# Row maxima of an attention layer as pairs of 64-row matmuls, in an order of their own among the score matmuls

## The chip, the cores and the metric

One Trainium2 chip, one of its cores. The metric is device time in microseconds (us) for one launch of the whole layer, as the median of several runs.

## What is computed

A transformer layer over 4 sequences of 1024 tokens, 128 wide: attention with 16 heads of 8 dimensions and a softmax over all keys, a projection with residual and layer norm, and then eight experts of which each token takes two, again with a layer norm. The change touches the attention alone:

```python
q = split_heads(_tlin(x, w_q, s_q, b_q))
k = split_heads(_tlin(x, w_k, s_k, b_k))
v = split_heads(_tlin(x, w_v, s_v, b_v))
scores = jnp.einsum('bhqd,bhkd->bhqk', q, k) / jnp.sqrt(jnp.float32(HEAD))
attn = jax.nn.softmax(scores, axis=-1)
ctx = jnp.einsum('bhqk,bhkd->bhqd', attn, v)
```

The numbers are float32. The kernel cuts each element of q and k into three bf16 parts, so one score is a sum over 3 x 3 products of parts times 8 dimensions: 72 rows of a bf16 matmul. The softmax subtracts the maximum of each row of scores before it takes exponentials.

## The kernel before

The attention goes by **units**: one unit is a group of 4 heads for one half (512) of the queries of a sequence, 32 units in all, four to a "macro" `m` (`uu` is the unit in the macro, `u` its number). A unit runs through eight **key steps** `kt` of 128 keys. In each key step TensorE does

- four score matmuls (`scores`, L419), one per head: 75 rows (72 rows of products and three that subtract the row maximum), 128 keys by 512 queries, into `score_ps`, a ring of three PSUM banks. ScalarE takes the exponential of each (L694) into `probs`, and a score matmul waits until the exponential three scores back is done;
- one **weighting** (`weigh`, L428): four float32 matmuls that multiply the exponentials of the key step before by the values and add to `acc`. Each gives nine columns, on a column tile of its own of the array. It waits for the exponential of the last head of the key step before, and in the first key step of a unit's own values also for `ctx_ready`, the copy that ScalarE makes of the finished `acc` of the unit before (`keep_context`, L653), which is queued on ScalarE behind the four exponentials of that key step;
- four **max blocks** (`max_block`, L406) of units that come later: 72 rows, 128 queries by 512 keys, into `block_ps`, another ring of three banks. VectorE takes the maximum of each block (L777), and a block waits until the maximum three blocks back is done.

The order on TensorE is written out by hand in `macro`: a plan (`block_plan`) gives the blocks of each key step. Key steps 0 to 3 do the second half of the blocks of the next unit, key steps 4 to 7 the first half of the unit after that. The first unit has five blocks in a key step (`first_plan`). Where the layer's later work (the "tile" of 128 tokens that is through with attention: transposes, projection, router, ranks) needs TensorE, its matmuls stand in fixed places of the key steps, most of them after the fourth score; the ranks (`epi_ranks`, L460 and L461) stand in key step 1 and wait for GpSimd, which waits for VectorE's routing in key step 0.

The rows of q and k come from DRAM (`q_dram`, `k_dram`) by DMAs that SyncE issues: `load_rows` has one for q and three for k per unit. At the start SyncE also stores the parts of q and k to DRAM in chunks (`store_chunk`, L289), and GpSimd cuts later chunks into parts (L1203 to L1209), each after an earlier chunk's store has landed. The maximum of a whole unit is joined on VectorE, cut by GpSimd (`cut_max`, L1215), transposed by TensorE (L413), and brought into the rows by one more DMA (`load_max`, L309).

Of the kernel before, what the change touches and what calls it, by code (L numbers as in the profile page):

```python
# [5 lines left out]
F32 = mybir.dt.float32  # L6
BF16 = mybir.dt.bfloat16
# [6 lines left out]
P = 128  # L14
# [24 lines left out]
RING = 3  # L39
REGION = T + P  # L40
# [27 lines left out]
def build(nc, x, xT, wqT, wkT, wvT, woT, s_q, s_k, s_v, s_o, b_q, b_k, b_v, b_o,  # L68
          Wr, br, W1, W2, W3, b1, b2, b3, out):
    with ExitStack() as ctx:  # L70
# [31 lines left out]
        k_rows = [k_mem[n][0:KROWS, :, :] for n in range(2)] + [k_more[0:KROWS, n, :, :] for n in range(2)]  # L102
        block_max = sb("block_max", [P, 2, 2, 16])
# [47 lines left out]
        def floats(t):  # L151
# [20 lines left out]
        xT_s = sb("xT_s", [P, 2, P])  # L172
        y_s = sb("y_s", [P, Y_SLOTS, HID])
        y_t = sb("y_t", [P, 2, HID])
# [25 lines left out]
            proj_done vproj_done v_kept qk_kept top_parts dve_parts pool_parts stored0 stored1 rows_ready0 rows_ready1 rows_ready2 rows_ready3 v_ready0 v_ready1 max_ready max_done maxT_ready max_steps max_rows  # L200
# [13 lines left out]
        v_ready = [s[f"v_ready{k}"] for k in range(2)]  # L214
        y_loaded = [s[f"y_loaded{k}"] for k in range(OUTS)]
# [7 lines left out]
        ROWS_DMAS = 1 + PARTS  # L223
# [7 lines left out]
        PER_KT = MAX_BLOCKS // KT  # L231
        block_plan = [[(1 if kt < KT // 2 else 2, (kt * PER_KT + n + MAX_BLOCKS // 2) % MAX_BLOCKS) for n in range(PER_KT)]
                      for kt in range(KT)]
        first_plan = [[(1 + n // MAX_BLOCKS, n % MAX_BLOCKS) for n in range(AHEAD_FIRST + 5 * kt, AHEAD_FIRST + 5 * kt + 5)]
                      for kt in range(KT)]
# [25 lines left out]
        def _(sp):  # L261
# [33 lines left out]
            def load_rows(m, uu):  # L295

                b, half, heads = m // 2, m % 2, slice(uu * GH, (uu + 1) * GH)
                sp.dma_start(q_rows[uu][0:ROWS, :],
                             q_dram[bass.ds(b, 1), :, :, bass.ds(half, 1), heads, :].rearrange("b i d n h q -> (b i d n) (h q)").unsqueeze(1)
                             .to_broadcast([PARTS * D, PARTS, GH * HALF])).then_inc(rows_ready[uu], 16)  # L300
                for i in range(PARTS):
                    sp.dma_start(k_rows[uu][i * PARTS * D:(i + 1) * PARTS * D, :, :].rearrange("r h t -> r (h t)"),
                                 k_dram[bass.ds(b, 1), :, :, heads, :].rearrange("b d j h t -> (b d j) (h t)")
                                 ).then_inc(rows_ready[uu], 16)

# [12 lines left out]
            for c in range(4, FIRST_CHUNKS):  # L318
                store_chunk(c)
                if c < 6:  # L320
                    at = c - 2
                    sp.dma_start(k_rows[at][ROWS:KROWS, :, :], k_rows[0][ROWS:KROWS, :, :]).then_inc(rows_ready[at], 16)
                    load_rows(0, at)
            load_max(0, 0)

            def macro(m, rows):
                for uu in range(4):
# [5 lines left out]
                    if rows:  # L333
# [3 lines left out]
                        load_rows(m + 1, uu)  # L337
                    if (m, uu) == (0, 2):
# [61 lines left out]
        def _(pe):  # L400
            def max_block(u, slot, i):
# [5 lines left out]
                                 k_rows[slot][0:ROWS, h, n * HALF:(n + 1) * HALF],  # L407
                                 start=True, stop=True).then_inc(s["max_ready"], 1)
# [93 lines left out]
            for i in range(AHEAD_FIRST):  # L502
                max_block(1, 1, i)

            def macro(m, epi, first, last, opening=False):
                for uu in range(4):
# [3 lines left out]
                    plan = first_plan if u == 0 else block_plan  # L510

                    def max_blocks(which):
                        for ahead, i in which:
                            if not (last and uu + ahead > 3):
                                max_block(u + ahead, (uu + ahead) % 4, i)

                    for kt in range(KT):
# [3 lines left out]
                        max_blocks(plan[kt][:1])  # L521
# [3 lines left out]
                        max_blocks(plan[kt][1:2])  # L525
# [820 lines left out]
```

## Time and profile before

| | us |
|---|---|
| median of three runs (1074.36 to 1078.25) | 1075.73 |
| the profiled execution | 1075.79 |
| its span | 1074.2 |
| attention, from about 57 to about 824 | 767 |
| one unit in the steady part (two weightings eight key steps apart) | 24.24 |

A row of the timeline has the start, the duration, the engine (PE is TensorE, PEld its loads of weights, DVE VectorE, ACT ScalarE, POOL GpSimd, SPq SyncE's issues), the line and the operation, what it writes and reads, the shape, and in square brackets how long the engine sat idle before and who ended that. The matmuls of a stream overlap, so the time that one costs is the distance from its start to the start of the next, not its duration.

### The profile page before, as it was taken

The numbers are of one execution on the slowest core, as the hardware profiler recorded it, in microseconds if no ns is written. First come the engines' busy times: TensorE is split into PE (matmuls) and PEld (weight loads), VectorE is DVE, ScalarE is ACT, GpSimd is POOL, SyncE is SP. The second block draws the span as 40 slices with busy tenths as digits, with TensorE's granted clock in tenths as the row PEclk, the third lists the DMA queues.
The fourth block names the chain that finished last, engine by engine and source line by source line (L and its number), as shares of the span: only waits on it lengthen the run. The fifth ranks groups of instructions, "written<-read, shape, count | busy, mean of one in ns | idle before, by whom it ended". The sixth has DMA issues, their size and how long they took to land.

```text
span 1074.2 us, 20615 instructions
## 1 busy us (share of the span) xinstructions
PE 1019.1 (95%) x6383; PEld 468.0 (44%) x6383; DVE 863.5 (80%) x2145; ACT 729.8 (68%) x1595; POOL 453.8 (42%) x1134
## 2 busy tenths in 40 slices
PE   7899999999999999999999999999999999999970
PEld 4222223333333333333333333333323999999970
DVE  4899888888888888888888888888863776776656
ACT  4057777777777777777777777777789555556534
POOL 8423333333433444433433344433334666643334
PEclk9679999999999999999999999999999999999995
DMA  6612261141115221111111222121014444454426
GB/s 185 180 31 64 72 167 35 45 117 39 40 39 138 59 53 39 44 40 40 39 40 39 54 53 45 42 42 39 7 30 135 159 149 163 152 183 162 159 93 228
DMA packets 56934, 92.38 MB, mean 86 GB/s; under 512 B 12422, under 2 KB 33542, under 8 KB 54518
## 3 DMA queue, kind: packets, MB, share of 16 engines
q1 hardware_dynamic: 50524, 80.68, 27.1%
q0 software_dynamic: 4720, 9.99, 2.9%
q8 instruction: 53, 0.87, 0.3%
q10 hardware_dynamic: 1584, 0.41, 0.2%
q14 instruction: 53, 0.43, 0.1%
HBM read 48.68 MB, written 18.37 MB: 62 GB/s over the span
## 4 chain that ended last, share of the span: by engine, by line
PE 74%; DVE 11%; SPq 4%; POOL 4%; issue 3%; DMA 2%; ACT 2%; ACTq 0%; POOLq 0%; DVEq 0%
PE acc L428 21%; PE score_ps L419 20%; PE block_ps L406 18%; DVE block_max L777 6%; PE score_ps L567 5%; POOL onehot L1142 2%; PE acc L577 2%; PE block_ps L577 2%; PE block_ps L567 1%; SPq L377 1%; PE misc L436 1%; SPq L379 1%; DVE probs L1007 1%; SPq L376 1%; ACT probs L694 1%
## 5 line engine op out<-in xcount | busy, mean ns | idle before, releaser
L777 DVE TENSOR_REDUCE block_max<-block_ps 128x1 f32<-128x512 f32 x1024 | 654.8, 681 | 88.3 <-PE block_ps L406 82.6
L694 ACT ACTIVATE probs<-score_ps 128x512 f32<-128x512 f32 x1024 | 556.4, 604 | 196.2 <-PE score_ps L419 190.7
L428 PE MATMUL acc<-probs,v_grp 128*9 128x512 f32 x2048 | 268.6, 596 | 0.1
L406 PE MATMUL block_ps<-k_mem,q_mem 72*128 72x512 bf16 x512 | 202.9, 399 | 2.9 <-DVE v_last L758 1.4
L419 PE MATMUL score_ps<-q_mem,k_mem 75*128 75x512 bf16 x512 | 197.3, 385 | 0.0
L406 PE MATMUL block_ps<-spare,q_mem 72*128 72x512 bf16 x512 | 194.4, 380 | 0.0
L419 PE MATMUL score_ps<-q_mem,spare 75*128 75x512 bf16 x512 | 192.9, 382 | 1.4 <-ACT probs L694 0.6
L419 PEld LDWEIGHTS score_ps<-q_mem,spare 75*128 75x128 bf16 x512 | 49.5, 97 | 149.0 <-ACT probs L694 116.7
L419 PEld LDWEIGHTS score_ps<-q_mem,k_mem 75*128 75x128 bf16 x512 | 50.2, 98 | 138.5 <-ACT probs L694 103.8
L1305 POOL DMA_INDIRECT y_disp<-y_s,dest_s x71 | 69.4, 978 | 93.4 <-DVE y_s L1020 86.2
L567 PE MATMUL score_ps<-xT_s,k_mem 128*128 128x128 f32 x760 | 98.1, 277 | 3.0 <-issue 2.3
L567 PEld LDWEIGHTS score_ps<-xT_s,k_mem 128*128 128x128 f32 x760 | 90.4, 192 | 5.8 <-issue 4.6
L709 ACT ACTIVATE probs<-score_ps,k_mem 128x128 f32<-128x128 f32 x192 | 54.9, 369 | 53.9 <-PE score_ps L567 53.9
L406 PEld LDWEIGHTS block_ps<-k_mem,q_mem 72*128 72x128 bf16 x512 | 51.4, 101 | 77.0 <-DVE block_max L777 41.1
L1188 POOL DMA_INDIRECT x_disp<-xrow,pos_u x64 | 66.4, 1038 | 28.3 <-POOL pos_u L1180 18.5
L406 PEld LDWEIGHTS block_ps<-spare,q_mem 72*128 72x128 bf16 x512 | 51.0, 100 | 59.9 <-DVE block_max L777 25.6
L1139 POOL CAST top_f<-top_i 128x2 f32<-128x2 uint32 x32 | 5.9, 186 | 165.0 <-DVE top_i L838 165.0
L428 PEld LDWEIGHTS acc<-probs,v_grp 128*9 128x9 f32 x2048 | 30.4, 88 | 91.8 <-ACT probs L694 74.6
L1121 POOL TENSOR_SCALAR rstd<-mv 128x1 f32<-128x1 f32 x32 | 8.0, 249 | 101.4 <-DVE mv L821 101.1
L704 ACT COPY k_mem<-w 128x512 f32 x71 | 45.0, 634 | 0.5 <-issue 0.3
L1007 DVE SCALAR_TENSOR_TENSOR probs<-block_ps,k_mem,probs 128x128 f32<-128x128 f32 x96 | 27.0, 344 | 20.3 <-ACT probs L709 19.9
L1007 DVE SCALAR_TENSOR_TENSOR probs<-score_ps,k_mem,probs 128x128 f32<-128x128 f32 x96 | 27.1, 345 | 19.6 <-ACT probs L709 19.6
(180 smaller groups left out, 1103.0 us busy)
## 6 DMA issues: line engine op xcount, KB each, us to landing
k_mem<-wb SPq DMA_DIRECT2D x48, 324.0 KB
q_mem<-q_dram SPq DMA_DIRECT2D x32, 288.0 KB
k_mem<-k_dram SPq DMA_DIRECT2D x48, 192.0 KB
spare<-k_dram SPq DMA_DIRECT2D x48, 192.0 KB
x_s<-x_disp SPq DMA_DIRECT2D x71, 65.0 KB
spare<-y_disp SPq DMA_DIRECT2D x8, 512.0 KB, 6.7
q_mem<-wb SPq DMA_DIRECT2D x12, 324.0 KB
x_all<-wb SPq DMA_DIRECT2D x11, 324.0 KB
```

What stands on the lines that cost most here:

```text
L406: nc.tensor.matmul(block_ps[:, (u * MAX_BLOCKS + i) % RING, :], q_rows[slot][0:ROWS, q:q + P], k_rows[slot][0:ROWS, h, n * HALF:(n + 1) * ...
L419: nc.tensor.matmul(score_ps[:, n % RING, :], k_rows[slot][:, h, kt * P:(kt + 1) * P], q_rows[slot][:, h * HALF:(h + 1) * HALF], start=True ...
L428: ins = nc.tensor.matmul(acc[32 * h:32 * h + VW, :], v_grp[slot][:, kt, h, :], probs[:, kt % 2, h, :], start=(kt == 0), stop=(kt == KT - 1 ...
L567: ins = nc.tensor.matmul(ffn_up[k % 2][n][:, c * P:(c + 1) * P], w, xT_s[:, k % 2, :], start=True, stop=True)
L577: ins = nc.tensor.matmul(yp[k % 2], hid_s[:, k % 2, c, :], w3[:, bass.ds(e, 1), c, :].rearrange("p e o -> p (e o)"), start=(c == 0), stop= ...
L694: nc.scalar.activation(probs[:, kt % 2, h, :], score_ps[:, (n * GH + h) % RING, :], ACT.Exp, scale=SCALE).then_inc(s["exp_done"], 1)
L704: nc.scalar.copy(w1_s[:, slot, :].unsqueeze(1), w1[:, bass.ds(e, 1), :]).then_inc(s["w1_ready"], 1)
L709: nc.scalar.activation(gate_s[:, k % 2, c, :], ffn_up[k % 2][0][:, c * P:(c + 1) * P], ACT.Silu, bias=wb_s[k][:, DFF + c:DFF + c + 1]).the ...
L777: nc.vector.tensor_reduce(block_max[:, odd, i % 2, i // 2:i // 2 + 1], block_ps[:, (u * MAX_BLOCKS + i) % RING, :], AX.X, ALU.max).then_in ...
L1007: nc.vector.scalar_tensor_tensor(out=hid_s[:, k % 2, c, :], in0=ffn_up[k % 2][1][:, c * P:(c + 1) * P], scalar=wb_s[k][:, DFF + FC + c:DFF ...
L1188: nc.gpsimd.indirect_dma_start(out=x_disp[:, :], out_offset=bass.IndirectOffsetOnAxis(ap=pos_u[:, at + rr, k:k + 1], axis=0), in_=rows[:, ...
L1305: nc.gpsimd.indirect_dma_start(out=y_disp[:, :], out_offset=bass.IndirectOffsetOnAxis(ap=dest_s[:, k, 0:1], axis=0), in_=y_s[:, k, :], in_ ...
```

## The change

Max blocks go in pairs. A pair is the same 128 queries and 512 keys' half of two heads, the first or second head of the group with the third or fourth: the first matmul reads rows 0 to 63 of the unit's rows as before, the second rows 64 to 127 of two new tiles, `pair_q` and `pair_k`, which hold copies of the rows of the group's last two heads. So that a block fits in 64 rows, the product of the two smallest parts is left out of the maximum (it stays in the scores, whose rows are in another order now). The unit that is worked on ahead of everything (`u` = 0) keeps its single blocks for its own maxima.

The order in a key step becomes score, score, pair, weighting, score, pair, score. One wait stands ahead of a pair, for two free banks at once. `load_rows` issues seven DMAs in place of four, and `load_pair` five more per unit, after it on SyncE's queue. The experts' small tiles `xT_s`, `y_s` and `y_t`, used after the attention, move into `pair_k`.

```diff
-        ROWS_DMAS = 1 + PARTS
+        ROWS_DMAS, PAIR_DMAS = 7, 5
...
+            def load_pair(u):
+
+                m, uu, slot = u // 4, u % 4, u % 2
+                b, half, heads = m // 2, m % 2, slice(uu * GH + 2, (uu + 1) * GH)
+                for i, at, copies in ((slice(0, 2), 0, 3), (slice(2, 3), 48, 2)):
+                    rows = D * (i.stop - i.start)
+                    sp.dma_start(pair_q[LOW + at:LOW + at + rows * copies, slot, :],
...
+                for at, parts_of in ((0, slice(0, 3)), (24, slice(0, 3)), (48, slice(0, 2))):
...
                         load_rows(m + 1, uu)
+                    u = 4 * m + uu + 3
+                    if u < 4 * MACROS:
+                        if not rows:
+                            sp.wait_ge(s["score_ready"], (u - 2) * KT * GH)
+                        sp.wait_ge(s["max_ready"], (u - 1) * MAX_BLOCKS)
+                        load_pair(u)
...
+            def max_pair(u, slot, p):
+
+                at, h, n, q = u * MAX_BLOCKS + 2 * p, p // 8, p % 2, p // 2 % 4 * P
+                pe.wait_ge(s["max_done"], at + 2)
+                nc.tensor.matmul(block_ps[:, at % RING, :], q_rows[slot][0:LOW, h * HALF + q:h * HALF + q + P],
+                                 k_rows[slot][0:LOW, h, n * HALF:(n + 1) * HALF],
+                                 start=True, stop=True).then_inc(s["max_ready"], 1)
+                nc.tensor.matmul(block_ps[:, (at + 1) % RING, :], pair_q[LOW:P, u % 2, h * HALF + q:h * HALF + q + P],
+                                 pair_k[LOW:P, u % 2, h, n * HALF:(n + 1) * HALF],
                                  start=True, stop=True).then_inc(s["max_ready"], 1)
...
                     for kt in range(KT):
...
-                        max_blocks(plan[kt][:1])
                         if kt == 0:
                             pe.wait_ge(s["max_rows"], (u + 1) * 16)
                         scores(u, kt, 0, slot)
-                        max_blocks(plan[kt][1:2])
                         scores(u, kt, 1, slot)
-                        if kt == 1 and epi and not (first and uu == 0):
-                            epi_ranks(e - 1, (uu - 1) % 4, misc, e)
-                        max_blocks(plan[kt][2:3])
-                        scores(u, kt, 2, slot)
+                        max_pairs(plan[kt][:1])
                         if kt == 1:
                             pe.wait_ge(v_ready[uu % 2], groups_copied(m, uu))
-                        max_blocks(plan[kt][3:4])
                         if kt > 0:
                             weigh(u, kt - 1, uu % 2)
                         elif not (opening and uu == 0):
                             weigh(u - 1, KT - 1, (uu - 1) % 2)
-                        max_blocks(plan[kt][4:])
+                        scores(u, kt, 2, slot)
+                        if kt == 1 and epi and not (first and uu == 0):
+                            epi_ranks(e - 1, (uu - 1) % 4, misc, e)
+                        max_pairs(plan[kt][1:2])
                         scores(u, kt, 3, slot)
+                        max_pairs(plan[kt][2:])
```

TensorE's order in a steady unit, key steps 0 to 2, before (score, block, and in the weighting four rows of nine columns):

```order
L428 MATMUL acc<-probs,v_grp 9x512 x3
L419 MATMUL score_ps<-q_mem,k_mem 128x512 [waits exp_done]
L406 MATMUL block_ps<-spare,q_mem 128x512 [waits max_done]
L419 MATMUL score_ps<-q_mem,k_mem 128x512 [waits exp_done]
L406 MATMUL block_ps<-spare,q_mem 128x512 [waits max_done]
L419 MATMUL score_ps<-q_mem,k_mem 128x512 [waits exp_done]
L460 MATMUL misc<-chosen,before 128x8 [waits choose_steps]
L461 MATMUL misc<-chosen,ones 128x8
L406 MATMUL block_ps<-spare,q_mem 128x512 [waits max_done]
L419 MATMUL score_ps<-q_mem,k_mem 128x512 [waits exp_done]
L406 MATMUL block_ps<-spare,q_mem 128x512 [waits max_done,v_ready1]
L428 MATMUL acc<-probs,v_grp 9x512 [waits exp_done,ctx_ready]
```

The same place after (L460 and L463 are the two halves of a pair, L476 the scores, L485 the weighting, L517 and L518 the ranks):

```order
L485 MATMUL acc<-probs,v_grp 9x512 x3
L476 MATMUL score_ps<-q_mem,spare 128x512 [waits exp_done]
L460 MATMUL block_ps<-k_mem,q_mem 128x512 [waits max_done]
L463 MATMUL block_ps<-pair_k,pair_q 128x512
L476 MATMUL score_ps<-q_mem,spare 128x512 [waits exp_done] x3
L460 MATMUL block_ps<-k_mem,q_mem 128x512 [waits max_done]
L463 MATMUL block_ps<-pair_k,pair_q 128x512
L485 MATMUL acc<-probs,v_grp 9x512 [waits exp_done,ctx_ready,v_ready0]
L485 MATMUL acc<-probs,v_grp 9x512 x3
L476 MATMUL score_ps<-q_mem,k_mem 128x512 [waits exp_done]
L517 MATMUL misc<-chosen,before 128x8 [waits choose_steps]
L518 MATMUL misc<-chosen,ones 128x8
```

Between the fourth score of a key step and the next weighting there stood three scores and four blocks; now there stand two scores and a pair. The ranks, which stood ahead of the weighting, stand behind it.

SyncE's queue in one steady unit, before:

```order
L302 DMA k_mem<-k_dram 24x4096 x3
L309 DMA q_mem<-max_rows_s 3x16x128 [waits max_steps]
L298 DMA q_mem<-q_dram 72x1x2048 [waits score_ready]
L302 DMA k_mem<-k_dram 24x4096 x3
L309 DMA q_mem<-max_rows_s 3x16x128 [waits max_steps]
```

and after:

```order
L347 DMA q_mem<-max_rows_s 3x16x128 [waits max_steps]
L312 DMA q_mem<-q_dram 48x1x2048 [waits score_ready]
L316 DMA q_mem<-q_dram 16x1x2048
L316 DMA q_mem<-q_dram 8x2048
L325 DMA k_mem<-k_dram 24x4096 x2
L325 DMA k_mem<-k_dram 16x1x4096
L325 DMA k_mem<-k_dram 8x4096
L335 DMA pair_q<-q_dram 48x1x1024 [waits max_ready]
L335 DMA pair_q<-q_dram 16x1x1024
L340 DMA pair_k<-k_dram 24x2048 x2
L340 DMA pair_k<-k_dram 16x1x2048
```

Twelve issues stand now between two `load_max`, where four stood.

## Rows read from the trace of the kernel before

**Rows 1.** The page, busy time, share of the span and instructions of each engine.

```profile
PE 1019.1 (95%) x6383; PEld 468.0 (44%) x6383; DVE 863.5 (80%) x2145; ACT 729.8 (68%) x1595; POOL 453.8 (42%) x1134
```

**Rows 2.** Stretch 600 to 700: PE, PEld, DVE, ACT, POOL busy, granted clock, DMA.

```profile
600.00:700.00 100.00, 99.57 (x584) 32.58 (x581) 88.20 (x185) 75.10 (x154) 39.77 (x125) 1.00 0.19 44
```

**Rows 3.** Timeline of TensorE, steady units: weightings, and the block and score beside one.

```profile
597.36 1.04 PE L428 MATMUL acc<-probs,v_grp 128*9 128x512 f32 x8
...
618.77 1.05 PE L428 MATMUL acc<-probs,v_grp 128*9 128x512 f32 x8
...
621.29 0.38 PE L406 MATMUL block_ps<-k_mem,q_mem 72*128 72x512 bf16 x1
621.60 1.05 PE L428 MATMUL acc<-probs,v_grp 128*9 128x512 f32 x8
622.58 0.39 PE L419 MATMUL score_ps<-q_mem,spare 75*128 75x512 bf16 x1
```

**Rows 4.** Timeline of TensorE, key step 5: score, transpose of the maxima (48 columns), block.

```profile
607.59 0.39 PE L419 MATMUL score_ps<-q_mem,spare 75*128 75x512 bf16 x1
607.91 0.24 PE L413 MATMUL misc<-ident_b,max_cut 128*48 128x128 bf16 x1
608.08 0.39 PE L406 MATMUL block_ps<-k_mem,q_mem 72*128 72x512 bf16 x1
```

**Rows 5.** Timeline of TensorE from 606.66 to 606.70: a weighting's first round on four column tiles.

```profile
606.61 0.62 PE L428 MATMUL acc<-probs,v_grp 128*9 128x512 f32 x4
```

**Rows 6.** Timeline of all engines: a block, its maximum, the next weight load waiting for that.

```profile
604.99 0.38 PE L406 MATMUL block_ps<-k_mem,q_mem 72*128 72x512 bf16 x1
...
605.41 0.69 DVE L777 TENSOR_REDUCE block_max<-block_ps 128x1 f32<-128x512 f32 x1 [0.48 <-PE block_ps L406]
...
606.15 0.10 PEld L406 LDWEIGHTS block_ps<-k_mem,q_mem 72*128 72x128 bf16 x1 [0.19 <-DVE block_max L777]
```

**Rows 7.** VectorE: four maxima back to back (timeline), and all of 600 to 700 by group.

```profile
611.44 2.48 DVE L777 TENSOR_REDUCE block_max<-block_ps 128x1 f32<-128x512 f32 x4 [0.26 <-PE block_ps L406]
```

```profile
L777 DVE TENSOR_REDUCE block_max<-block_ps 128x1 f32<-128x512 f32 x134 | 86.3, 680 | 12.6 <-PE block_ps L406 11.6
```

**Rows 8.** Timeline of all engines, last two units, where no blocks are left.

```profile
797.83 0.39 PE L419 MATMUL score_ps<-q_mem,spare 75*128 75x512 bf16 x1
...
798.90 0.10 PEld L419 LDWEIGHTS score_ps<-q_mem,spare 75*128 75x128 bf16 x1 [0.53 <-ACT probs L694]
...
807.76 0.60 ACT L694 ACTIVATE probs<-score_ps 128x512 f32<-128x512 f32 x1 [0.32 <-PE score_ps L419]
...
808.26 0.58 ACT L653 COPY spare<-acc 128x512 f32<-128x512 f32 x1
...
808.91 0.15 PEld L428 LDWEIGHTS acc<-probs,v_grp 128*9 128x9 f32 x8 [0.40 <-issue]
```

**Rows 9.** Timeline of all engines: the score ahead of the ranks, the ranks' weight load.

```profile
302.48 0.38 PE L419 MATMUL score_ps<-q_mem,spare 75*128 75x512 bf16 x1
...
302.96 0.10 PEld L460 LDWEIGHTS misc<-chosen,before 128*128 128x128 bf16 x1 [0.60 <-POOL chosen L1144]
```

**Rows 10.** SyncE's issues of one unit's rows, steady part.

```profile
614.05 0.82 SPq L298 DMA_DIRECT2D q_mem<-q_dram  x1
614.90 1.62 SPq L302 DMA_DIRECT2D spare<-k_dram  x3
```

**Rows 11.** The start: a chunk's store, a later chunk's split, the maxima cut, the first score.

```profile
33.47 2.19 SPq L289 DMA_DIRECT2D k_dram<-parts  x3
```

```profile
43.45 0.61 POOL L1203 CAST parts<-wb 128x512 bf16<-128x512 f32 x1 [2.79 <-DMA k_dram<-parts]
...
51.31 0.20 POOL L1215 CAST max_cut<-row_max 128x16 bf16<-128x16 f32 x1 [3.38 <-DVE row_max L783]
```

```profile
57.43 0.63 PE L419 MATMUL score_ps<-q_mem,k_mem 75*128 75x512 bf16 x1
```

More of the change, by code:

```diff
@@ L39 @@
 RING = 3
+PAIRS = MAX_BLOCKS // 2
+LOW = 64
 REGION = T + P
@@ L214, in build @@
         v_ready = [s[f"v_ready{k}"] for k in range(2)]
+        pair_rows = [s[f"pair_rows{k}"] for k in range(2)]
         y_loaded = [s[f"y_loaded{k}"] for k in range(OUTS)]
@@ L301, in load_rows @@
[L301 to L304 removed]
+                sp.dma_start(q_rows[uu][0:48, :],
+                             q_dram[bass.ds(b, 1), 0:2, :, bass.ds(half, 1), heads, :].rearrange("b i d n h q -> (b i d n) (h q)").unsqueeze(1)
+                             .to_broadcast([2 * D, PARTS, GH * HALF])).then_inc(rows_ready[uu], 16)
@@ new lines, in load_q, with load_k @@
+                for at, copies in ((48, 2), (LOW, 1)):
+                    sp.dma_start(q_rows[uu][at:at + copies * D, :],
+                                 q_dram[bass.ds(b, 1), 2:3, :, bass.ds(half, 1), heads, :].rearrange("b i d n h q -> (b i d n) (h q)").unsqueeze(1)
+                                 .to_broadcast([D, copies, GH * HALF])).then_inc(rows_ready[uu], 16)
+            def load_k(m, uu):
+                b, heads = m // 2, slice(uu * GH, (uu + 1) * GH)
+                for at, parts_of in ((0, slice(0, 3)), (24, slice(0, 3)), (48, slice(0, 2)), (LOW, slice(2, 3))):
+                    rows = D * (parts_of.stop - parts_of.start)
+                    sp.dma_start(k_rows[uu][at:at + rows, :, :].rearrange("r h t -> r (h t)"),
+                                 k_dram[b, :, parts_of, heads, :].rearrange("d j h t -> d j (h t)")
+                                 ).then_inc(rows_ready[uu], 16)
@@ L501, in _ @@
             pe.wait_ge(rows_ready[1], ROWS_DMAS * 16)
-            for i in range(AHEAD_FIRST):
-                max_block(1, 1, i)
+            pe.wait_ge(pair_rows[1], pair_loads(1))
+            for p in range(AHEAD_FIRST // 2):
+                max_pair(1, 1, p)
             def macro(m, epi, first, last, opening=False):
@@ L509, in macro, with max_pairs @@
                     e = 4 * (m - LAG) + uu
-                    plan = first_plan if u == 0 else block_plan
-                    def max_blocks(which):
-                        for ahead, i in which:
+                    plan = first_pairs if u == 0 else pair_plan
+                    def max_pairs(which):
+                        for ahead, p in which:
                             if not (last and uu + ahead > 3):
-                                max_block(u + ahead, (uu + ahead) % 4, i)
+                                max_pair(u + ahead, (uu + ahead) % 4, p)
                     for kt in range(KT):
@@ L877, in run @@
                     for kt in range(KT):
-                        for n, (ahead, i) in enumerate((first_plan if u == 0 else block_plan)[kt]):
+                        pairs = (first_pairs if u == 0 else pair_plan)[kt]
+                        for n in range(2 * len(pairs)):
+                            ahead, p = pairs[n // 2]
                             if not (last and uu + ahead > 3):
-                                max_of_block(u + ahead, i, (uu + ahead) % 2)
+                                max_of_block(u + ahead, 2 * p + n % 2, (uu + ahead) % 2)
                             between(kt, n, uu, u, e, has_next, epi, first, m)
```

45 lines of the change are left out of this document (30 added, 15 removed).

## The prediction

> **What bounds the kernel now.** I read the page's busy shares first: TensorE 95%, VectorE 80%, ScalarE 68% [rows 1]. Shares are averages, so next the stretches: in a steady 100 us of attention TensorE is busy 99.57, VectorE 88.20 and ScalarE 75.10, at a granted clock of 1.00, the 2.4 GHz level [rows 2]. The timeline shows what the 99.57 is. A key step without tile work lasts from one weighting to the next, 621.60 - 618.77 = 2.83 us [rows 3]: 0.98 from the weighting to the next score, 0.31 from the last block to the weighting, and (2.83 - 0.98 - 0.31) / 7 = 0.22 for each of the other seven starts. Nothing there waits; TensorE's own work is the bound, and VectorE is close behind: it waits 12.6 us in 100 [rows 7], so it would need 24.24 x 0.874 = 21.2 us for a unit of 24.24 (621.60 - 597.36 [rows 3]). A unit is 8 x 2.83 = 22.64 and 1.60 of tile work. Units 4 to 29, 26 of them, are such full units.
>
> Two things in the rows matter for the change. **A change of the array's tiling costs.** Into the weighting (four column tiles) the start comes 0.31 - 0.22 = 0.09 late [rows 3]; into the 48-column transpose 0.32 - 0.22 = 0.10, and out of it a block starts 0.17 after 128 columns that are worth a quarter of 0.22, so 0.115 [rows 4]. I take **0.10** per change; 0.98 has one such exit in it. **Tiles run side by side.** Four matmuls of a weighting, each some 0.60 long, lie together in 0.62 [rows 5], so each starts within 0.01 of the one ahead. That is for column tiles; row tiles stand nowhere in this trace.
>
> **The change part by part.** It removes two of four blocks' turns in a key step, if the halves of a pair run together: 2 x 0.22 = 0.44 less. It adds changes of tiling: score to pair, pair to weighting, weighting to score, score to pair, pair to score make five where two stood, so 3 x 0.10 = 0.30 more. With a lag of the second half of 0.02 (bounds: 0.01 [rows 5], and 0.22, one after the other [rows 3]), TensorE's own sum is 0.98 (weighting to score) + 0.32 (score to pair) + 0.34 (pair to score) + 0.22 + 0.22 + 0.32 + 0.34 = 2.74. A change's bounds are 0, as from block to score now, and 0.115.
>
> The Trainium skill speaks against this kind of change: by TensorEngine Tiling (Array Packing), Key Properties, a change of the tiling mode, not of the tile alone, drains the array. By that rule the three added changes each cost what the measured ones do; were row tiles outside it, the sum would be 2.74 - 3 x 0.10 = 2.44. The rows on column tiles agree with it, no row here shows a change to row tiles.
>
> At 2.74 two loops between engines, hidden today, come next. *The weighting's loop.* The weighting waits for the exponential of the fourth score. That score now starts 0.98 + 0.32 + 0.34 = 1.64 after the weighting before, and from a score's start to the release of what waits for its exponential is 798.90 - 797.83 = 1.07 [rows 8]: 2.71. *The pair's loop.* A pair needs two free banks of three, so the first pair of a key step waits for the maximum of the first half of the pair before it. From block to maximum is 605.41 - 604.99 = 0.42, from there to the released load 0.74 [rows 6]; then pair to weighting 0.34, 0.98, score to pair 0.32: **2.80**. This is the longest, and the key step is 2.80 against 2.83. VectorE fits: four maxima at (2.48 - 0.69) / 3 = 0.60 [rows 7].
>
> A full unit then: 8 x 2.80 = 22.40. Of the 1.60 of tile work 302.96 - 302.48 - 0.22 = 0.26 is a wait of the ranks for GpSimd [rows 9]; they now stand a weighting later, 0.98, and that wait is covered. 1.34 stays; in six of the key steps it stands after the fourth score, where TensorE has 2.80 - 2.74 = 0.06 to spare, so 0.98 shows. **A new wait** is in key step 1: the weighting needs ScalarE's copy of the finished sums, queued behind the fourth exponential of key step 0. That exponential starts 1.64 + 0.42 after the weighting (the 1.07 less 0.60 and 0.05), the copy 0.50 later, the released load 0.65 after that [rows 8]: 3.21, so 0.41 over 2.80. In the kernel before three scores and four blocks covered it. Behind the waiting weighting stand the third score and the second pair, so ScalarE and VectorE wait too. VectorE's small operations between maxima may push a pair's first maximum: 0.10, an estimate (bounds 0 and 0.3). Sum 23.89, a gain of 0.35; times 26, **-9.1 us**.
>
> Elsewhere: units 1 to 3 have no ranks to win and pay the copy, 0. Unit 0 has five blocks a key step, now two or three pairs; a step of three is VectorE's at 6 x 0.60 = 3.6, mean 3.2 against 2.83 + 0.22 = 3.05: +1. The last 12 key steps have no blocks, 0.98 + 1.07 + 0.33 = 2.38 today and 0.98 + 0.22 + 1.07 = 2.27 then: -1.3. In the steady part SyncE's eight more issues after the four (0.82 and 1.62 for three [rows 10]) make some 8 us in the first third of a unit; the rows are needed in its middle, 12.1 later, and `load_max` comes after that, so 0, with half a unit as cover.
>
> **The start** pays. Ahead of the chunk's store at 33.47 [rows 11] SyncE gets three times three issues and five for a pair: 5 x 0.82 + 9 x 0.54 = 9 us. The split at 43.45 waits for that store's landing, and GpSimd then cuts the unit's maxima, for which it had 3.38 to spare; the first score at 57.43 hangs on that: +5 (bounds 0, if the store waited for GpSimd anyway, since its three issues take 0.73 each there, and 9).
>
> Sum: -9.1 + 0 + 1 - 1.3 + 5 = -4.4 on 1075.8, **1071 us**; the profiled execution (1075.79, span 1074.2) stands on the median, 1075.73.
>
> **The rivals.** *Changes to row tiles are cheap* (0.05). Pair's loop 2.70, TensorE 2.54 and 0.16 to spare: 21.6 + 0.55 + 0.41 + 0.10 = 22.7 a unit, so 26 x -1.55 = -40 and 1039; at 0.07 it is 1051. For: fewer rows of the array may drain sooner. Against: four changes in the rows lie between 0.09 and 0.115. If they cost nothing, VectorE's 21.2 is the floor: 1075.8 - 26 x 3 = 998 before the start. The skill's tiling page, PSUM Bottleneck, states such an end, as tiling speeds up TensorE and not the emptying of PSUM; VectorE's 21.2 bears out only that it is near. I give that floor 2 in 100.
>
> *The second half lags* by the exposed load of its weights, 0.10 by the load's own duration [rows 6]: pair's loop 2.88, TensorE 2.90, a unit 23.2 + 1.34 + 0.3 + 0.1 = 24.9, so 26 x 0.7 = +18 and 1100 with the start. It turns the sign from a lag of about 0.05. For: two matmuls stream from two sets of rows and write two banks at once, which no row shows. Against: the four tiles that start together [rows 5]. This is the case on the other side.
>
> *The pair does not run side by side at all* (the change doesn't do what it says): the lag is 0.22, TensorE 3.14, a unit 26.7, +64, with the early units and the start 1154.
>
> *Rows come late*: the twelve issues push a unit's rows past its middle. At 1 us a unit it is 1075.8 - 4.4 + 29 = 1100. Against: the cover above.
>
> **How the numbers follow.** The forecast, 1060 to 1082, has 0.40; cheap changes 0.22; a lag or a change above 0.115, 1082 to 1108, 0.22; one after the other 0.12; late rows 0.04. A measurement of this kernel tells about 0.3%, 3.2 us, from no change. Of the forecast 0.23 is faster than that, 0.12 within it, 0.05 slower; with the others faster 0.45, same 0.12, slower 0.43. The likeliest case alone has 1060 to 1082. The range to 1040 and 1108 takes in most of the cheap case and all of the lag, and leaves out 0.17.
>
> **What would show it.** In the timeline of a key step without tile work: the two halves of a pair within 0.02; 0.32 from score to pair and 0.34 from pair to the next; 2.80 from weighting to weighting, with the first pair's load waiting for VectorE; in key step 1 a weighting that starts 3.2 after the one before, released by the copy; no wait ahead of the ranks; the first score at about 62. The forecast is wrong if halves start 0.05 or more apart, if a change costs 0.07 or less, if VectorE shows no idle time, or if TensorE waits for DMAs in a unit's middle.

## The result and the profile after

| | us |
|---|---|
| changed kernel, median of 11 runs (1066.6 to 1073.17) | 1069.03 |
| kernel before, median of 11 runs beside them | 1076.71 |
| ratio, with its 95% interval | 0.9929 (0.991 to 0.9948) |
| the profiled execution of the changed kernel | 1067.6 |
| its span (1074.2 before) | 1066.0 |

Faster by 0.7%, with the end of the interval at 0.5%. The page of the changed kernel, busy time by engine, answers to [rows 1]:

```profile
PE 991.1 (93%) x6383; PEld 425.6 (40%) x6383; DVE 869.7 (82%) x2145; ACT 744.5 (70%) x1595; POOL 454.1 (43%) x1134
```

TensorE lost 28 us of busy time, the span only 8.2. In the steady stretch (PE, PEld, DVE, ACT, POOL busy, granted clock, DMA, as in [rows 2]) and for VectorE's maxima there (as in [rows 7]) the changed kernel has

```profile
600.00:700.00 100.00, 98.46 (x602) 27.86 (x598) 91.70 (x189) 79.07 (x158) 40.44 (x130) 1.00 0.26 58
```

```profile
L835 DVE TENSOR_REDUCE block_max<-block_ps 128x1 f32<-128x512 f32 x137 | 88.5, 682 | 8.3 <-PE block_ps L463 7.4
```

So TensorE still sets the pace; VectorE waits 8.3 us in 100 where it waited 12.6. A key step without tile work, from weighting to weighting, on TensorE's timeline, answers to [rows 3]:

```profile
96.14 1.05 PE L485 MATMUL acc<-probs,v_grp 128*9 128x512 f32 x8
97.12 0.39 PE L476 MATMUL score_ps<-q_mem,k_mem 75*128 75x512 bf16 x1
97.44 0.39 PE L460 MATMUL block_ps<-spare,q_mem 64*128 64x512 bf16 x1
97.45 0.39 PE L463 MATMUL block_ps<-pair_k,pair_q 64*128 64x512 bf16 x1
97.77 0.82 PE L476 MATMUL score_ps<-q_mem,k_mem 75*128 75x512 bf16 x3
98.62 0.39 PE L460 MATMUL block_ps<-spare,q_mem 64*128 64x512 bf16 x1
98.62 0.39 PE L463 MATMUL block_ps<-pair_k,pair_q 64*128 64x512 bf16 x1
98.94 1.04 PE L485 MATMUL acc<-probs,v_grp 128*9 128x512 f32 x8
```

The first pair's weight load in that step, on the timeline of all engines:

```profile
98.61 0.09 PEld L460 LDWEIGHTS block_ps<-spare,q_mem 64*128 64x128 bf16 x1 [0.32 <-DVE block_max L835]
```

The halves of a pair start 0.00 to 0.01 apart; each way between score and pair is 0.32; the step lasts 98.94 - 96.14 = 2.80. Three scores and the way into a pair would take 0.22 + 0.22 + 0.32 = 0.76; they take 98.62 - 97.77 = 0.85, so 0.09 is a wait of the first pair, and its load was released by VectorE's maximum. TensorE's own sum is then 0.98 + 0.32 + 0.32 + 0.22 + 0.22 + 0.32 + 0.32 = 2.70. In the steady part, where seven of eight key steps have tile work between two scores, a unit is 23.55 against 24.23 (here and below by SyncE's first issue for the next rows, which waits for the unit's last score).

By stretches of the two profiled runs:

| | before | after | difference | predicted |
|---|---|---|---|---|
| start and unit 0, to the first such issue | 85.53 | 86.64 | +1.1 | +6 |
| units 1 to 3 | 68.67 | 68.86 | +0.2 | 0 |
| units 4 to 27 | 581.00 | 569.83 | -11.2 | -8.4 |
| units 28 to 31, to the last weighting | 90.37 | 90.99 | +0.6 | -2.0 |
| after the last weighting | 248.63 | 249.68 | +1.0 | 0 |

After the last weighting the kernels below, all but the one with both halves on one row tile, took between 248.5 and 252.2, so the 1.0 there says nothing of the change. Units 4 to 27 could have given 24 x 0.675 = 16.2 us and kept 11.2: 3.3 of the missing 5.0 are waits for rows, listed next, and the rest was not taken apart. All waits of TensorE between 170 and 780 in the changed kernel (line, who ended the wait, us in total, times, longest):

```profile
PE acc L485 <- ACT spare L710: 9.3, 26, 0.4
PE score_ps L476 <- issue: 3.3, 3, 1.8
```

The first is the weighting of key step 1 behind the copy of the finished sums, and it is part of the 23.55; ahead of the ranks no wait is left. On the timelines of ScalarE and TensorE:

```profile
608.33 1.04 PE L485 MATMUL acc<-probs,v_grp 128*9 128x512 f32 x8
...
611.55 1.05 PE L485 MATMUL acc<-probs,v_grp 128*9 128x512 f32 x8 [0.36 <-ACT spare L710]
```

```profile
610.87 0.58 ACT L710 COPY spare<-acc 128x512 f32<-128x512 f32 x1
```

The second stands at the first score of key step 4, ahead of which TensorE waits for the rows and the row copies of the unit after next: 1.28 us in unit 7, 1.76 in unit 11 and 0.29 in unit 21. SyncE's issues and TensorE's timeline in unit 7:

```profile
226.38 0.59 SPq L312 DMA_DIRECT2D q_mem<-q_dram  x1
...
230.20 1.29 SPq L335 DMA_DIRECT2D pair_q<-q_dram  x2
231.53 1.59 SPq L340 DMA_DIRECT2D pair_k<-k_dram  x3
233.18 0.44 SPq L388 DMA_DIRECT2D w<-in_W  x1
```

```profile
238.21 0.28 PE L498 MATMUL misc<-ident,ctx_n 128*128 128x128 f32 x1
239.76 0.59 PE L476 MATMUL score_ps<-q_mem,spare 75*128 75x512 bf16 x2 [1.28 <-issue]
```

The twelve issues, the five row copies last, end 6.7 us into the unit. The copies are wanted at 239.76 - 1.28 = 238.48, 5.4 us later, and a 2 MB load of weights (L388) comes right behind them on the queue. Unit 11 is the same with the other weights; unit 21 has no load of weights behind its copies.

At the end, where no blocks are left, the change made key steps longer. TensorE and ScalarE in the changed kernel, one key step, answers to [rows 8]:

```profile
787.67 1.04 PE L485 MATMUL acc<-probs,v_grp 128*9 128x512 f32 x8
788.64 0.60 PE L476 MATMUL score_ps<-q_mem,spare 75*128 75x512 bf16 x2
789.07 2.06 ACT L751 ACTIVATE probs<-score_ps 128x512 f32<-128x512 f32 x4 [0.48 <-PE score_ps L476]
789.35 0.76 PE L476 MATMUL score_ps<-q_mem,spare 75*128 75x512 bf16 x2
790.21 1.05 PE L485 MATMUL acc<-probs,v_grp 128*9 128x512 f32 x8
```

790.21 - 787.67 = 2.54 against 2.38. Four exponentials stand back to back behind the weighting, 2.06 us long; in the kernel before, the third score came ahead of the weighting.

### The profile page after: what moved, and what is told of

Same layout as the page of the kernel before. It is cut to its first block, busy times and chain, and to the rows that moved or that the text cites. A ratio compares the mean times of both kernels' runs of the same rounds, so it can differ in the third digit from the quotient of the medians.

```text
span 1066.0 us, 20836 instructions
## 1 busy us (share of the span) xinstructions
PE 991.1 (93%) x6383; PEld 425.6 (40%) x6383; DVE 869.7 (82%) x2145; ACT 744.5 (70%) x1595; POOL 454.1 (43%) x1134
## 4 chain that ended last, share of the span: by engine, by line
PE 78%; DVE 5%; SPq 4%; issue 4%; ACT 3%; POOL 3%; DMA 2%; ACTq 0%; POOLq 0%
PE score_ps L476 24%; PE acc L485 24%; PE block_ps L460 14%; PE score_ps L624 6%; PE block_ps L634 2%; PE acc L634 2%; PE block_ps L624 2%; ACT spare L710 2%; PE misc L493 1%; DVE probs L1067 1%; ACT probs L751 1%; DMA k_mem<-wb 1%; DVE stats L1108 1%; DVE block_max L835 1%; POOL k_mem L1153 1%
## 5 line engine op out<-in xcount | busy, mean ns | idle before, releaser
L485 PE MATMUL acc<-probs,v_grp 128*9 128x512 f32 x2048 | 268.6, 596 | 12.5 <-ACT spare L710 11.4
L463 PE MATMUL block_ps<-pair_k,pair_q 64*128 64x512 bf16 x496 | 193.6, 390 | 0.0
L476 PE MATMUL score_ps<-q_mem,spare 75*128 75x512 bf16 x512 | 169.3, 385 | 4.6 <-issue 3.0
L476 PE MATMUL score_ps<-q_mem,k_mem 75*128 75x512 bf16 x512 | 171.7, 388 | 1.4 <-DMA q_mem<-max_rows_s 1.1
L476 PEld LDWEIGHTS score_ps<-q_mem,spare 75*128 75x128 bf16 x512 | 44.9, 99 | 165.0 <-ACT probs L751 132.1
L476 PEld LDWEIGHTS score_ps<-q_mem,k_mem 75*128 75x128 bf16 x512 | 45.7, 99 | 162.0 <-ACT probs L751 126.4
L1365 POOL DMA_INDIRECT y_disp<-pair_k,dest_s x71 | 69.5, 979 | 93.9 <-DVE pair_k L1080 86.7
L460 PE MATMUL block_ps<-spare,q_mem 64*128 64x512 bf16 x256 | 99.0, 387 | 2.3 <-DVE block_max L835 1.7
L624 PE MATMUL score_ps<-pair_k,k_mem 128*128 128x128 f32 x760 | 98.2, 278 | 3.1 <-issue 3.0
L460 PE MATMUL block_ps<-k_mem,q_mem 64*128 64x512 bf16 x240 | 94.6, 394 | 4.3 <-DVE block_max L835 3.6
L624 PEld LDWEIGHTS score_ps<-pair_k,k_mem 128*128 128x128 f32 x760 | 90.5, 192 | 5.7 <-issue 4.9
L485 PEld LDWEIGHTS acc<-probs,v_grp 128*9 128x9 f32 x2048 | 31.4, 89 | 72.6 <-ACT probs L751 37.9
L460 PEld LDWEIGHTS block_ps<-spare,q_mem 64*128 64x128 bf16 x256 | 23.7, 93 | 72.3 <-DVE block_max L835 46.0
L460 PEld LDWEIGHTS block_ps<-k_mem,q_mem 64*128 64x128 bf16 x240 | 22.3, 93 | 72.1 <-DVE block_max L835 47.3
L463 PEld LDWEIGHTS block_ps<-pair_k,pair_q 64*128 64x128 bf16 x496 | 46.1, 93 | 0.0
```

Source lines behind the costliest of these rows:

```text
L460: nc.tensor.matmul(block_ps[:, at % RING, :], q_rows[slot][0:LOW, h * HALF + q:h * HALF + q + P], k_rows[slot][0:LOW, h, n * HALF:(n + 1) ...
L463: nc.tensor.matmul(block_ps[:, (at + 1) % RING, :], pair_q[LOW:P, u % 2, h * HALF + q:h * HALF + q + P], pair_k[LOW:P, u % 2, h, n * HALF: ...
L476: nc.tensor.matmul(score_ps[:, n % RING, :], k_rows[slot][:, h, kt * P:(kt + 1) * P], q_rows[slot][:, h * HALF:(h + 1) * HALF], start=True ...
L485: ins = nc.tensor.matmul(acc[32 * h:32 * h + VW, :], v_grp[slot][:, kt, h, :], probs[:, kt % 2, h, :], start=(kt == 0), stop=(kt == KT - 1 ...
L624: ins = nc.tensor.matmul(ffn_up[k % 2][n][:, c * P:(c + 1) * P], w, xT_s[:, k % 2, :], start=True, stop=True)
L1365: nc.gpsimd.indirect_dma_start(out=y_disp[:, :], out_offset=bass.IndirectOffsetOnAxis(ap=dest_s[:, k, 0:1], axis=0), in_=y_s[:, k, :], in_ ...
```

## The experiments

Theory: the two row tiles run side by side, a change of tiling costs 0.10, TensorE's own sum sets the key step, and the gain is cut by three things outside it (the copy of the sums, row copies that land late, the blockless end). Rivals: the order makes the gain and the row tiles none; the late rows come from the weights alone; the end has another cause. The kernel before ran again beside the experiments: 1075.66 us beside one row tile, the order alone, the earlier copy of the sums and the weights in pieces, 1074.48 beside the others. Gains are compared by these.

**Both halves on one row tile.** All pairs read their second half from the rows themselves:

```diff
-nc.tensor.matmul(block_ps[:, (at + 1) % RING, :], pair_q[LOW:P, u % 2, h * HALF + q:h * HALF + q + P],
-                 pair_k[LOW:P, u % 2, h, n * HALF:(n + 1) * HALF],
+nc.tensor.matmul(block_ps[:, (at + 1) % RING, :], q_rows[slot][0:LOW, (h + 2) * HALF + q:(h + 2) * HALF + q + P],
+                 k_rows[slot][0:LOW, h + 2, n * HALF:(n + 1) * HALF],
```

> The changed kernel, but the second half of a pair reads rows 0 to 63 of its own head from the unit's rows, so both halves lie on the same row tile; the copies are still loaded and not read. Theory (the gain is the second half running beside the first): the halves start 0.22 apart instead of 0.00 to 0.01, TensorE's sum of a key step goes from 2.70 to 3.14, a full unit from 23.55 to about 26.5, the whole to about 1150 us. Rival (the gain comes from the new order and the fewer rows, not from two tiles at once): within 5 us of the changed kernel's 1069.

Measured: 1794.58 us, ratio 1.668 (1.662 to 1.675). Neither the theory nor the rival had this. The stretch from 60 to 1400 (columns as above) and a pair on TensorE's timeline:

```profile
60.00:1400.00 1340.00, 1340.00 (x3922) 234.59 (x3921) 621.87 (x1206) 532.66 (x1023) 257.27 (x764) 0.50 0.15 37
```

```profile
1001.03 0.60 PE L460 MATMUL block_ps<-k_mem,q_mem 64*128 64x512 bf16 x1
1001.43 0.63 PE L463 MATMUL block_ps<-k_mem,q_mem 64*128 64x512 bf16 x1
```

TensorE had no idle time in 1340 us, and its granted clock was 0.50, the 1.2 GHz level, throughout; in the changed kernel it is 1.00. The halves are 0.40 apart, one after the other, but at that level. The clock had fallen at some 34 us, as it does in the start of the kernel before and of the changed one, and it did not come back when the attention began. The last pair starts at 1509.33, and in the key steps behind it, which have no pairs, the clock is 0.50 from 1512 to 1514, 0.70 in the next 2 us and 1.00 from 1516 to 1518. So the time says nothing of what side by side is worth at 2.4 GHz; the next run asks that in another form.

**Half of the pairs on one row tile.** As above, but only for the first pair of a key step (`n == 0`):

```diff
-pair_q[LOW:P, u % 2, h * HALF + q:h * HALF + q + P],
-pair_k[LOW:P, u % 2, h, n * HALF:(n + 1) * HALF],
+q_rows[slot][0:LOW, (h + 2) * HALF + q:(h + 2) * HALF + q + P] if n == 0 else pair_q[LOW:P, u % 2, h * HALF + q:h * HALF + q + P],
+k_rows[slot][0:LOW, h + 2, n * HALF:(n + 1) * HALF] if n == 0 else pair_k[LOW:P, u % 2, h, n * HALF:(n + 1) * HALF],
```

> Of the two pairs of a key step, the first reads both halves from the rows of the heads themselves, so that its second half is on the upper row tile too; the second pair stays as in the changed kernel. (With all pairs on one row tile the granted clock stayed at 0.50 and the times could not be read.) Theory: two row tiles run side by side. The second half of the first pair then starts about 0.2 us behind the first half and the second pair's halves 0.00 to 0.01 apart, the key step grows from 2.70 to about 2.90, the unit from 23.55 to about 25.2, and the time by 31 x 1.6 = 50 us to about 1119 us, if the granted clock stays at 1.00. Rival: the tile makes no difference and the halves are close for another reason: both pairs alike, 1069. Rival: pairs on one row tile hold the clock down also when they are half of all pairs: granted clock 0.50 through the steady part and some 1700 us, which would leave open what the side-by-side run is worth at the upper level.

Measured, one run: 1111.86 us. Its steady stretch and a key step on TensorE's timeline:

```profile
600.00:700.00 100.00, 99.31 (x565) 26.57 (x564) 86.38 (x177) 75.25 (x149) 38.71 (x123) 1.00 0.25 57
```

```profile
604.01 0.39 PE L460 MATMUL block_ps<-spare,q_mem 64*128 64x512 bf16 x1
604.24 0.38 PE L463 MATMUL block_ps<-spare,q_mem 64*128 64x512 bf16 x1
604.54 1.05 PE L485 MATMUL acc<-probs,v_grp 128*9 128x512 f32 x8
...
605.84 0.39 PE L460 MATMUL block_ps<-spare,q_mem 64*128 64x512 bf16 x1
605.85 0.39 PE L463 MATMUL block_ps<-pair_k,pair_q 64*128 64x512 bf16 x1
```

The clock is 1.00, so both kinds of pair can be read in one key step: 0.23 between halves on one row tile, 0.01 on two. A unit is 25.02, 1.47 more than 23.55: 8 x 0.23 = 1.84, less the 0.36 that the weighting had waited for the copy; that wait no longer stands in this run, since TensorE comes later there. Side by side is shown, and its worth is 0.23 - 0.01 = 0.22 a pair.

**The order alone.** Blocks of 72 rows, both halves on the rows themselves, in the new order with one wait for each pair. The row copies are still loaded, and not read:

```diff
-nc.tensor.matmul(block_ps[:, at % RING, :], q_rows[slot][0:LOW, h * HALF + q:h * HALF + q + P],
-                 k_rows[slot][0:LOW, h, n * HALF:(n + 1) * HALF],
+nc.tensor.matmul(block_ps[:, at % RING, :], q_rows[slot][0:ROWS, h * HALF + q:h * HALF + q + P],
+                 k_rows[slot][0:ROWS, h, n * HALF:(n + 1) * HALF],
...
-nc.tensor.matmul(block_ps[:, (at + 1) % RING, :], pair_q[LOW:P, u % 2, h * HALF + q:h * HALF + q + P],
-                 pair_k[LOW:P, u % 2, h, n * HALF:(n + 1) * HALF],
+nc.tensor.matmul(block_ps[:, (at + 1) % RING, :], q_rows[slot][0:ROWS, (h + 2) * HALF + q:(h + 2) * HALF + q + P],
+                 k_rows[slot][0:ROWS, h + 2, n * HALF:(n + 1) * HALF],
```

> The changed kernel's order and its one wait per pair, but both blocks of a pair as single 72-row matmuls on the whole array, as before the change. Theory (three more changes of tiling cost 0.10 each, and the order by itself brings only the ranks' 0.26 a unit): TensorE's sum 2.83 again with two changes, the loop of the pair about 2.89, a unit about 24.2, the whole 1076 to 1082 us. Rival (the order is what gains): 1070 or less.

Measured: 1093.74 us, ratio 1.0151 (1.0113 to 1.0189), slower than expected. TensorE's timeline of it:

```profile
610.22 0.39 PE L476 MATMUL score_ps<-q_mem,spare 75*128 75x512 bf16 x1
610.45 0.38 PE L460 MATMUL block_ps<-spare,q_mem 72*128 72x512 bf16 x1
610.67 0.38 PE L463 MATMUL block_ps<-spare,q_mem 72*128 72x512 bf16 x1
610.88 0.38 PE L476 MATMUL score_ps<-q_mem,spare 75*128 75x512 bf16 x1
```

Between score and block of 72 rows it is 0.21 to 0.23 both ways, where a pair on two row tiles has 0.32: that is the 0.10 for a change of tiling, read in the same order. The unit is 24.38, 0.15 over the kernel before. The ranks' wait of 0.26 is gone, and the key step that ends with the weighting behind the copy lasts 606.29 - 603.06 = 3.23, which is 0.40 over 2.83; the profile lists 0.25 of it as a wait for the copy. A key step without tile work takes 100.91 - 98.00 = 2.91, near the 2.89 of the expectation, so the pair's loop binds there. Over the run the new order, with its row loads, costs 18 us (1093.74 - 1075.66, the kernel before beside it), by the two profiled runs 2.6 to the end of unit 0, 2.6 in units 1 to 3, 7.7 in the next 22, 2.9 from there to the last weighting, 1.9 after it. So the row tiles are worth some 25 us (18.1 and the gain of 7.7; 1093.74 - 1069.03 is 24.7), and the order takes 18 of them: the rival that the order makes the gain falls.

**The copy of the sums earlier.** On ScalarE it goes ahead of the third exponential of key step 0, no longer behind the fourth:

```diff
+if (kt, h) == (0, 2) and not (opening and uu == 0):
+    keep_context(m - (uu == 0), (uu - 1) % 4)
...
-if kt == 0 and not (opening and uu == 0):
-    keep_context(m - (uu == 0), (uu - 1) % 4)
```

> The changed kernel with ScalarE's copy of the finished sums ahead of the third exponential of key step 0 instead of behind the fourth. Theory (the weighting of key step 1 waits 0.36 to 0.43 for that copy in each of 30 units and nothing else is late there): that wait goes, a full unit goes from 23.55 to about 23.15, the whole falls by about 11 to 12 us, to about 1057. Rival (another loop, VectorE's maxima or the exponential of the fourth score, is as late): less than 3 us.

Measured: 1061.29 us, ratio 0.9851 (0.982 to 0.9882). TensorE's and ScalarE's timelines around key step 0, and all waits of TensorE from 170 to 780:

```profile
607.50 1.05 PE L485 MATMUL acc<-probs,v_grp 128*9 128x512 f32 x8
...
610.39 1.04 PE L485 MATMUL acc<-probs,v_grp 128*9 128x512 f32 x8
```

```profile
608.61 0.58 ACT L710 COPY spare<-acc 128x512 f32<-128x512 f32 x1 [0.32 <-PE acc L485]
```

```profile
PE score_ps L476 <- issue: 4.4, 6, 1.8
```

The step is 2.89 where it was 3.22, the unit 23.23, and the wait for the copy is gone. The gain over the changed kernel, some 7 us, is less than the 11 to 12 expected: a unit fell by 0.32, not 0.40, and what is left waits for rows more often, 4.4 us in six units in place of 3.3 in three. That a shorter unit leaves the rows less cover fits this, and was not tried by itself.

**The weights in pieces.** The two loads of 2 MB are cut into sixteen of 256 KB, one in each of units 6 to 21:

```diff
-    if (m, uu) == (1, 2):
...
+    piece = 4 * m + uu - 6
...
+    if 0 <= piece < E:
+        sp.dma_start(w1[:, piece, :], W1[piece]).then_inc(s["ld_ffn"], 16)
+    if E <= piece < 2 * E:
+        sp.dma_start(wb[:, piece - E, 0:DFF], W2[piece - E]).then_inc(s["ld_ffn"], 16)
```

> The changed kernel with the two 2 MB loads of expert weights, issued behind the rows of units 9 and 13, cut into 256 KB pieces, one per unit. Theory (TensorE waits 1.3 and 1.8 us in key step 4 of units 7 and 11 because the copies of the rows share the DMA engines with those loads): both waits go, the whole falls by about 3 us, to 1066. Rival (the copies come late by their own number of issues): the waits stay or move to other units, no change.

Measured: 1068.41 us, ratio 0.9931 (0.991 to 0.9951), no difference from the changed kernel that can be told. Units 7 and 11 had no wait now, but units 12 and 21 had, of 0.46 and 1.81 us, with a piece of 256 KB behind their copies. TensorE's timeline in unit 21:

```profile
571.97 0.59 PE L479 MATMUL score_ps<-q_mem,k_mem 75*128 75x512 bf16 x2 [1.81 <-issue]
```

The 2 MB loads alone are not the cause, then. That the copies are late because they are issued late is the other theory, and the next run tries it.

**The copies earlier.** `load_pair` goes ahead of SyncE's wait for the unit's last score and ahead of `load_rows`:

```diff
+    u = 4 * m + uu + 3
+    if rows and m > 0:
+        sp.wait_ge(s["max_ready"], (u - 1) * MAX_BLOCKS)
+        load_pair(u)
...
-    if u < 4 * MACROS:
+    if u < 4 * MACROS and not (rows and m > 0):
```

> The copies of the rows of a unit (load_pair) are issued from macro step 1 on as soon as the blocks of the unit two before have read their place, ahead of SyncE's wait for the scores and ahead of load_rows and the loads of the weights: about half a unit (12 us) earlier. Theory: the two late key steps (1.28 us in unit 7, 1.76 us in unit 11) come from copies that land just in time, issued at the start of a unit and wanted in its key step 4, and later still beside a 2 MB load. Both waits go, and with them such single ones as the run with the weights in pieces had: steady units all of 23.55, about 1066 us. Rival: the copies land late because the queue is slow whenever they are issued, and the waits move to other units: 1069. Rival: an earlier load of the copies delays load_max of the next unit or store work on the same queue: over 1069, with a new wait at the first score of a unit.

Measured: 1066.51 us, ratio 0.9915 (0.9886 to 0.9944). SyncE's issues in unit 7, and the first scores of its key step 4 on TensorE's timeline:

```profile
226.33 1.32 SPq L335 DMA_DIRECT2D pair_q<-q_dram  x2
227.70 1.57 SPq L340 DMA_DIRECT2D pair_k<-k_dram  x3
229.39 0.59 SPq L312 DMA_DIRECT2D q_mem<-q_dram  x1
...
233.17 0.42 SPq L391 DMA_DIRECT2D w<-in_W  x1
```

```profile
241.33 0.60 PE L479 MATMUL score_ps<-q_mem,spare 75*128 75x512 bf16 x2
```

With the same 2 MB behind the same twelve issues no unit waits for rows any more. The step was smaller than the expectation said: the copies start 3 us ahead of the unit's first issue, not half a unit, because `load_max` ahead of them on the queue comes late. The last of the copies is issued by 229.27, where the unit begins, and not 6.7 us into it, and that is enough. The gain, 2.5 us by the medians and 0.3 by the kernel before beside each, lies within what the two intervals can tell apart, so it is the trace that shows the waits gone.

**The third score ahead of the weighting, at the end.** In the 12 blockless key steps alone:

```diff
+    bare = last and uu + plan[kt][0][0] > 3
+    if bare:
+        scores(u, kt, 2, slot)
...
-    scores(u, kt, 2, slot)
+    if not bare:
+        scores(u, kt, 2, slot)
```

> In the 12 blockless key steps at the end the third score goes ahead of the weighting again, as before the change. Theory: the changed kernel's 2.545 us there (2.38 before) comes from the third and fourth score standing right behind the weighting, so that the exponentials queue; with the third score ahead the key step is 2.38 again, 12 x 0.165 = 2 us less from the first of them to the last weighting. Rival: the longer step has another cause (the copies, the loads of the weights of the second half): still 2.545.

Measured, one run: 1071.31 us. Its total can't show 2 us, since its start and unit 0 took 3.5 us longer than in the changed kernel's profiled run (below). The key steps can; TensorE's timeline:

```profile
790.33 1.05 PE L485 MATMUL acc<-probs,v_grp 128*9 128x512 f32 x8
...
792.71 1.05 PE L485 MATMUL acc<-probs,v_grp 128*9 128x512 f32 x8
```

2.38 again: 12 x 0.165 = 2.0 us. From the issue at the end of unit 27 to the last weighting it is 819.43 - 730.20 = 89.23, against 90.99.

**All mends together.** The copy of the sums and the row copies earlier, the third score ahead at the end, and in the start the row copies of unit 2 behind the first `load_max`:

```diff
-        if at > 1:
-            load_pair(at - 1)
+        if at == 2:
+            load_pair(1)
 load_max(0, 0)
+load_pair(2)
```

> All four mends together: the copy of the finished sums ahead of the third exponential, the row copies half a unit earlier, the third score ahead of the weighting in the blockless key steps, and in the start the third copy of rows behind the load of the first maxima. Theory: they touch different places and add up: 7.7 us for the copy (1069.0 to 1061.3, measured), 3 for the row copies, 2 for the end, 1 for the start: about 1055 us, ratio to before 0.980. Rival: they cover the same time (the end of the attention gives some back, or the copy's run had part of the 3 us already): 1058 to 1061.

Measured: 1051.79 us (1048.76 to 1056.03), ratio 0.9777 (0.9753 to 0.9801), three times the gain of the change as it was. Its steady stretch:

```profile
600.00:700.00 100.00, 99.87 (x611) 28.59 (x613) 92.35 (x189) 79.82 (x161) 44.16 (x143) 1.00 0.27 64
```

TensorE is busy 99.87 of 100 us and the unit is 23.23. The mends gave 17.2 us together by the medians, 22.7 - 7.7 = 15.0 by the kernel before beside each, both more than the 13.7 of the expectation. They are not independent: the earlier copy of the sums by itself had 4.4 us of waits for rows (above), and with the row copies earlier these are gone too. The edit in the start was not run by itself, and no gain of it is shown: the first score waits for `load_max` 1.11 us in the changed kernel's profiled run and not here, but it comes at 57.77, no earlier than the 57.09 there, and unit 0 ends at 87.86.

## Why the prediction was right, and where it was not

The time fell 2 us below the forecast of 1071. That it came so near is in part luck, since errors of both signs met: by the table of stretches the start and unit 0 cost 4.9 us less than forecast and units 4 to 27 gave 2.8 more, while units 28 to 31 fell 2.6 short and the tail took 1.0. Step by step:

- *A change of tiling costs 0.10*: as measured. 0.32 from score to pair and from pair to score, 0.21 to 0.23 without the change, so the rival of cheap changes falls. (The prediction speaks of four such changes in its rows; it reads a price for three.) By the Trainium skill (TensorEngine Tiling (Array Packing), Key Properties) a change of tiling mode drains the engine; the 0.10 at row tiles agrees with that.
- *The second half lags by 0.02*: mis-sized. It is 0.00 to 0.01 on two row tiles, and 0.23 on one. The Trainium skill's TensorE: Matmul & The Clock Gate, Part 3, has tiles start about 4 ns apart; the rows agree. The prediction's lag stood twice in TensorE's sum, so 2.74 should have been 2.70. The rivals of a lag and of one after the other fall.
- *The pair's loop, 2.80*: right where a key step has no tile work (98.94 - 96.14, released by VectorE's maximum). But in the steady part seven of eight have some, and there TensorE's sum with that work is longer than the loop. At the prediction's six key steps the unit's sum should have taken off 2.80 - 2.70 = 0.10 of slack each in place of 0.06: 0.24 too much.
- *VectorE's small operations, 0.10*: not there; its maxima wait 8.3 us in 100 for TensorE. With this and the 0.24 the unit comes to 23.89 - 0.34 = 23.55, which is what it measured. That it fits to the last digit is chance, as the work stands in seven steps: read off the timeline, the unit is 8 x 2.70 and 0.52 in the step with the copy and 1.43 of tile work in the other seven. The gain of a unit was 0.68, not 0.35; this is the largest term that was mis-sized.
- *The new wait for the copy*: as predicted, 3.21 against 3.22 from weighting to weighting. *The ranks' wait*: gone, as predicted.
- *Late rows, 0*: this step failed. "Half a unit as cover" counted from the first issue; from the last it is 5.4 us, with a load of 2 MB behind it. In the profiled run it cost 3.3 us in three units, and in the kernel with the copy earlier 4.4 in six; a wait for DMAs in a unit's middle was one of the prediction's own signs of being wrong. The rival named the right place with a price too high.
- *The last 12 key steps, -1.3*: wrong sign; about +2. The step was taken as the fourth score's start plus one exponential. But the third and fourth scores now come 0.22 apart right behind the weighting, an exponential takes 0.6, and so the fourth queues behind the third.
- *The start, +5*: this step failed too. The first score came at 57.09, not at about 62. GpSimd's and TensorE's timelines in the changed kernel:

```profile
45.29 0.61 POOL L1263 CAST parts<-wb 128x512 bf16<-128x512 f32 x1 [4.91 <-DMA k_dram<-parts]
...
49.86 0.20 POOL L1275 CAST max_cut<-row_max 128x16 bf16<-128x16 f32 x1
```

```profile
57.09 1.03 PE L476 MATMUL score_ps<-q_mem,k_mem 75*128 75x512 bf16 x2 [1.11 <-DMA q_mem<-max_rows_s]
```

The store did move by 7 us (33.47 to 40.76), but the split that waits for it only from 43.45 to 45.29: the store landed 7.8 us after its issues before, 2.7 after them now. GpSimd's 3.38 to spare covered that, and it cuts the maxima at 49.86, earlier than before (51.31). In four other kernels with the same start (the weights in pieces, the row copies earlier, the order at the end, the copy of the sums earlier) the first score came at 58.1 to 58.8, and unit 0 ended at 87.82, 89.96, 90.11 and 90.61 in place of 86.64. What the last three pay beyond that lies behind the first score, 31.8 to 31.9 us to the end of unit 0 in place of 29.55: there the granted clock came to 1.00 at about 71, 72 and 72, in the first of the four at 66 and in the changed kernel at 65. So the cost of start and unit 0 is between 1 and 5 us with the run, by another path than the predicted one, and where it comes near the forecast that is luck. What sets the moment was not tried.

## What to carry to other kernels

Price an interleaving by each engine's own sum and each loop between engines, but for the key steps as they are, with the other work that stands in them: a loop that is longest in an empty step may bind in none of the others. Where the order of one engine changes, follow what its neighbours queue behind the moved work (here ScalarE's copy, 0.36 us a unit, and ScalarE's exponentials at the end), since moving that work and the row copies too was worth more (15.0 us) than the change itself (7.7). Count the cover of a load from its last issue, not the first, and look at what is queued behind it.

## What the runs showed of the hardware

The granted clock was not expected to depend on the tile. With all pairs on one row tile it stayed at 0.50 from 60 to 1400 us though TensorE was never idle, and it came to 1.00 only behind the last of these pairs. With half of them there it was 1.00, with blocks of 72 rows on the same rows 1.00, and with both row tiles at once 1.00. What in those pairs holds it down was not tried. Where a kernel moves work to half of the rows, the granted clock is the first thing to look at.

In the start the clock falls to 0.50 in each of these kernels and comes back at a moment that differs by some 7 us between runs with the same instructions there. In the changed kernel's profiled run (the columns as above):

```profile
60.00:70.00 10.00, 9.27 (x41) 1.67 (x39) 8.03 (x13) 5.23 (x10) 2.18 (x3) 0.76 0.18 50
```

and in that of the kernel with the row copies earlier:

```profile
60.00:70.00 10.00, 9.52 (x34) 1.40 (x33) 7.32 (x12) 4.45 (x8) 3.74 (x5) 0.50 0.26 71
```
